# Four sums of x blocks moved from VectorE to GpSimd in a two-layer adapter FFN

### What is the reference?

```python
def lora_add(base, inp, A, B):
    Ab = A[layer_idx][lora_indices]
    Bb = B[layer_idx][lora_indices]
    t = jnp.einsum('bri,bni->bnr', Ab, inp)
    return base + jnp.einsum('bor,bnr->bno', Bb, t) * SCALE
gate = lora_add(jnp.einsum('bnh,fh->bnf', x, W_gate), x, A_gate, B_gate)
up = lora_add(jnp.einsum('bnh,fh->bnf', x, W_up), x, A_up, B_up)
act = jax.nn.silu(gate) * up
down = lora_add(jnp.einsum('bnf,hf->bnh', act, W_down), act, A_down, B_down)
...
x = x + ffn(cond(x))   # this twice, with other weights; x is 8 x 128 x 512, fp32
```

### What was edited?

The four sums run as GpSimd instructions behind its transfers of x and ahead of its copies of B; the waits inside them are the same. VectorE's low part of each sum, which used to follow the sum on the same engine, now waits for it.

```diff
@@ gpsimd
+            def sum_t(t):
+                k01, k23 = XF[:, 0:2], XF[:, 2:4]
+                if t == T1:
+                    for k in range(HALVES * KD):
+                        pool.wait_ge(x_in[k], 16)
+                elif t != T3:
+                    pool.wait_ge(tx_sum, t)
+                one, two, op = {T1: (k01[:, :, half(1)], k01[:, :, half(0)], ALU.subtract),
+                                T2: (k23[:, :, half(1)], TF[:, T1], ALU.add),
+                                T3: (k23[:, :, half(1)], k01[:, :, half(1)], ALU.add),
+                                T4: (k23[:, :, half(0)], TF[:, T2], ALU.subtract)}[t]
+                nc.gpsimd.tensor_tensor(TF[:, t], one, two, op).then_inc(tx_sum, 1)
+
+            for t in range(4):
+                sum_t(t)
             for c in range(2, FC):
                 copy_b(c)
@@ vector
-            def sum_t(t):
...
-                nc.vector.tensor_tensor(TF[:, t], one, two, op).then_inc(tx_sum, 1)
-
             def split_t(t):
+                dve.wait_ge(tx_sum, t + 1)
                 dve.wait_ge(tx_hi, t + 1)
                 dve.wait_ge(t_done, 2)
                 rest(TXL[:, t], TF[:, t], TXH[:, t]).then_inc(tx_lo, 1)
@@ vector, order of the work
             split_a(1)
-            sum_t(T1)
             dve.wait_ge(cst_in, 16)
             mask_t(0)
...
             split_w(2)
-            sum_t(T2)
-            sum_t(T3)
             act_plain(0, 0)
...
             act_plain(1, 1)
-            sum_t(T4)
             sum_w(3)
```

### What does the profiler show before the change?

The page is one execution under the profiler, slowest core; times in us unless marked ns, Lnnn a source line. Parts: engine busy times, 40 slices in busy tenths (PEclk is TensorE's granted clock), DMA queues, the critical chain, the costliest instruction groups (busy, mean ns, idle before and its releaser), DMA issues.

```text
span 302.9 us, 4203 instructions
## 1 busy us (share of the span) xinstructions
PE 298.0 (98%) x1400; PEld 247.5 (82%) x1400; DVE 190.9 (63%) x388; ACT 138.9 (46%) x250; POOL 8.6 (3%) x21
## 2 busy tenths in 40 slices
PE   8999999999999999999999999999999999999995
PEld 6798887888888888888888878888889986888884
DVE  1599899736667584866656568946755227677162
ACT  4479957515465645556364545744504224011000
POOL 1400000000000000000000000000000000000000
PEclk9999999999999999999999999999999999999999
DMA  6836522423130404041014657300000000000033
GB/s 176 266 89 176 181 89 81 116 89 99 41 121 18 128 13 132 10 121 36 17 37 127 232 230 262 122 0 2 0 0 3 0 0 2 0 0 2 0 140 139
DMA packets 13575, 24.97 MB, mean 82 GB/s; under 512 B 2994, under 2 KB 6466, under 8 KB 13170
## 3 DMA queue, kind: packets, MB, share of 16 engines
q1 hardware_dynamic: 12722, 22.37, 23.0%
q0 software_dynamic: 832, 2.34, 3.0%
HBM read 21.42 MB, written 2.10 MB: 78 GB/s over the span
## 4 chain that ended last, share of the span: by engine, by line
PE 93%; DVE 3%; ACT 2%; issue 1%; POOL 0%; ACTq 0%; POOLq 0%
PE bank L1050 24%; PE bank L1051 24%; PE bank L1052 24%; PE bank L1292 4%; PE bank L1070 3%; PE bank L1293 2%; PE bank L1156 2%; PE bank L1123 2%; PE bank L1122 2%; DVE act L752 1%; PE bank L1304 1%; PE bank L1065 1%; PE bank L1064 1%; PE bank L1305 1%; PE bank L1163 1%
## 5 line engine op out<-in xcount | busy, mean ns | idle before, releaser
L1050 PE MATMUL bank<-PH,WSH 128*128 128x512 f32 x88 | 34.7, 395 | 0.3 <-ACT bank L364 0.2
L1051 PE MATMUL bank<-PL,WSH 128*128 128x512 f32 x88 | 34.5, 392 | 0.0
L1052 PE MATMUL bank<-PH,WSL 128*128 128x512 f32 x88 | 34.3, 390 | 0.0
L1050 PE MATMUL bank<-TXH,WSH 128*128 128x512 f32 x64 | 25.0, 391 | 0.0
L1051 PE MATMUL bank<-TXL,WSH 128*128 128x512 f32 x64 | 25.0, 391 | 0.0
L1052 PE MATMUL bank<-TXH,WSL 128*128 128x512 f32 x64 | 24.9, 389 | 0.0
L1050 PEld LDWEIGHTS bank<-PH,WSH 128*128 128x128 f32 x88 | 16.6, 188 | 4.0 <-ACT bank L364 0.6
L1052 PEld LDWEIGHTS bank<-PH,WSL 128*128 128x128 f32 x88 | 16.5, 188 | 3.6
L1051 PEld LDWEIGHTS bank<-PL,WSH 128*128 128x128 f32 x88 | 16.6, 189 | 2.7
L427 ACT ACTIVATE sil<-bank 128x512 f32<-128x512 f32 x22 | 12.8, 594 | 12.1 <-PE bank L1070 12.1
L364 ACT ACTIVATE A0H<-act 128x512 fp32r<-128x512 f32 x11 | 6.9, 629 | 22.5 <-DVE act L761 21.0
(11 more groups left out here) (207 smaller groups left out, 717.9 us busy)
## 6 DMA issues: line engine op xcount, KB each, us to landing
wd_raw<-in_w_dn SPq DMA_DIRECT2D x22, 256.0 KB, 2.9
w_raw<-in_w_gu SPq DMA_DIRECT2D x9, 512.0 KB, 3.5
out_t<-XF SPq DMA_DIRECT2D x8, 256.0 KB, 2.1
v_raw<-in_l_v SPq DMA_DIRECT2D x1, 1792.0 KB, 7.4
s_raw<-in_l_s SPq DMA_DIRECT2D x1, 1536.0 KB, 6.5
b_raw<-in_b_gu SPq DMA_DIRECT2D x88, 16.0 KB, 1.7
BGU<-BGU POOLq DMA_DIRECT2D x9, 128.0 KB, 2.2
XF<-in_x SPq DMA_DIRECT2D x4, 256.0 KB, 5.4
```

The costliest lines, as they stand in the source:

```text
L1050: nc.tensor.matmul(bank, wh, mh, start=start, stop=False, skip_group_check=True)
L1051: nc.tensor.matmul(bank, wh, ml, start=False, stop=False, skip_group_check=True)
L1052: return nc.tensor.matmul(bank, wl, mh, start=False, stop=stop, skip_group_check=True)
```

### How fast was the old version?

| | before |
|---|---|
| time, median of 3 runs | 304.8 us (304.76 to 305.29) |
| profiled execution, its own time | 304.69 us |
| its span | 302.9 us |
| TensorE matmul busy | 298.0 us (98%) |
| VectorE busy | 190.9 us (63%) |
| ScalarE busy | 138.9 us (46%) |
| GpSimd busy | 8.6 us (3%) |
| granted TensorE clock, mean | 1.0 |
| chain that ended last | PE 93%, DVE 3%, ACT 2% |

### Did it help?

The edit cost 3.3% of the run time.

The changed kernel takes 314.77 us, the median of 4 runs (314.3 to 315.19), against 305.03 us beside it: 1.033 times as long, 95% interval 1.031 to 1.034. That is 9.7 us slower. The profiled execution has a span of 312.4 us against 302.9 us.

A forecast was written before the change was run, and what follows sets the result against it. TensorE was taken to bound the kernel: 304.8 less 0.2 us gives 304.6 at best. With between one (1.8 us) and two (4.1 us) sums ahead of the adapter matrices, 307.5 us was predicted, range 304.5 to 312.5.

The forecast's parts named there:

- its one later wait of 0.2 us: TensorE's only data wait after its start, ending with the first copy into the gate bank; best case 304.6 us.
- Each sum at 2 to 3 us, and in time for ScalarE: GpSimd's four sums, 8 to 12 us, done by about 29 us; ScalarE splits the first at about 32 us.
- The mechanism: A running GpSimd sum holds up VectorE's two-input operations, about 2.3 us per sum; chance a little over one half.
- How many sums fall ahead of the adapter matrices: Sums falling before VectorE finishes the adapter matrices' low parts, needed by TensorE at 20.16 us: between one and two.
- The prediction's own price for four: Cost if all four sums fall before the adapter matrices' low parts are done: 8.7 us.
- the price for one: Cost if one sum falls before the adapter matrices' low parts are done: 2.3 less 0.5 us slack, 1.8 us.
- The clock behind the wait: TensorE's clock after waiting for the adapter matrices; the prediction had no term for it.

### Why the prediction missed

**The main cause.** While a GpSimd instruction that reads SBUF runs, VectorE's subtractions with both inputs in SBUF stand still: one of 128 x 128 took 2.46 us instead of 0.28 us. The four sums ran back to back from 17.0 to 27.7 us, just where VectorE made the low parts of the adapter matrices. Those were ready at 28.1 us instead of 19.65 us. TensorE waited 1.55 us and 6.35 us, 7.9 us in all, and 2.0 us more went to its clock, which was halved behind the longer wait. Four GpSimd sums of the same size that nobody used, with the real ones left on VectorE, showed it without any new dependency: 315.6 us. Ten GpSimd memsets in the same place cost nothing: 304.85 us, against 304.59 us for the kernel before beside both.

**That TensorE bounds the kernel, and that moving the last sum can give back its one later wait of 0.2 us and no more**, held but for the size. The wait is gone in the changed kernel and in both variants of it that make the last sum on GpSimd, and stays in the four variants that leave that sum on VectorE, one of them slowed by 11 us. But the stretch around the wait became 0.5 us shorter (2.1 us before, 1.6 us after), not 0.2 us, as TensorE also started late and slowly around it. Beside the 10 us lost earlier it is small.

**Each sum at 2 to 3 us, and in time for ScalarE**, held: 2.39 to 2.91 us, the last one ended at 27.7 us, ScalarE took the first up at 41.5 us. The shortest, 2.39 us, is 1.96 times VectorE's 1.22 us. The Trainium skill, "GPSIMD Engine Reference", Performance versus the Vector engine, gives the same ratio, 1.96, for an fp32 add of 2048 columns; the trace agrees.

**The mechanism**, each sum holding VectorE's two-input operations while it runs, to which the prediction gave a chance of a little over one half, held. The Trainium skill, "SBUF — State Buffer", Who interferes with whom, states just this: a VectorE instruction with two SBUF inputs contends with a GpSimd instruction that reads SBUF, not with one that only writes. The runs agree: sums and copies held it (0.28 us became up to 2.46 us and 1.15 us), memsets did not (0.89 us for four, as before). With the sums moved behind the adapter work, VectorE's operations with one input in PSUM also kept their time under a sum (1.28 us for two). A VectorE operation with SBUF for its only input met no GpSimd sum or copy in these runs, so that case stays open.

**How many sums fall ahead of the adapter matrices** is the step that failed. The prediction took "between one and two" and gave no reason for it; it was all four. By time alone VectorE was 2.6 us from its end when the first sum began (17.04 against 19.65 us), which is about one sum. But a sum starts 0.1 us or less after the one before it, and for each of them VectorE finished only one or two instructions, however short; seven were left, with the one that met the first sum. The prediction's own price for four was 8.7 us of waiting, near the 7.9 us measured; with the first sum alone on GpSimd the kernel took 306.73 us, 1.95 us more than before, where the price for one was 1.8 us. The prices were near, the count was not.

**The clock behind the wait** was left out of the sum, and is the second step that failed. In the trace of the changed kernel it is 2.0 us. Filling the wait with 5.65 us of matmuls on zeros kept the clock at full and brought 314.8 us down to 312.8 us; set against the kernel before beside each, that is 1.6 us. The Trainium skill, "TensorE: Matmul & The Clock Gate", Part 1, What's actually happening, says that a monitor halves the array's clock by how busy it has been lately; the granted clock of 0.50 after 6.35 us of nothing agrees. With 7.9 us of waits and 2.0 us of clock, less the 0.5 us given back, the sum is 9.4 us; the two profiled spans differ by 9.5 us and the medians by 9.7 us.

### What carries over to other kernels?

An idle GpSimd is no free second VectorE. In these fp32 kernels each GpSimd sum or copy, which reads SBUF, stopped the VectorE operation with two SBUF inputs that it met until it was done. So 4.9 us of sums taken off VectorE finished its adapter work 8.4 us later (28.06 against 19.65 us). Before moving work there, look which VectorE rows lie in the stretch where it will run and how long TensorE can wait for them; count one such instruction or two for each GpSimd instruction, not what fits by time. Where the hold makes TensorE wait, add the matmuls behind the wait at half clock: waits of 1.8, 3.2 and 6.35 us had such matmuls behind them here, waits of up to 1.7 us had none.

### What did the runs show of the hardware that was not expected?

The hold shows in the profile as a longer instruction, not as idle time: from 17 to 30 us VectorE is busy 12.9 of the 13 us, with 11 instructions instead of 23. First before, then after the change (stretch, its length, VectorE's busy us and count, TensorE's granted clock, DMA share, GB/s):

```profile
17.00:30.00 13.00, 12.40 (x23) 1.00 0.45 116
17.00:30.00 13.00, 12.93 (x11) 0.83 0.39 113
```

A timeline that looks full hides it; the time of one instruction gives it away.

The clock can fall after TensorE is back at work. With the sums moved behind the adapter work it had waited only 1.8 us (to 42.41 us); the granted clock was 0.88 from 42 to 43 us, and 0.50 from 43 to 46 us, under dense matmuls. With copies on GpSimd it had waited 3.2 us (to 24.12 us), and the granted clock was 1.00 from 24 to 25 us and 0.50 from 26 to 29 us. Waits of 1.55 us in the changed kernel and of 1.7 us with one sum on GpSimd had no such fall. What decides between them these runs do not settle.
